# Two 16-head attentions: queries and normalisation move to ScalarE, scores from half of the rows, and one exponential per head in the second

### What is the reference?

```python
def softmax_one(x, axis=-1):
    m = jnp.max(x, axis=axis, keepdims=True)
    e = jnp.exp(x - m)
    return e / (jnp.exp(-m) * 0 + 1.0 + jnp.sum(e, axis=axis, keepdims=True))
...
qh = (q @ Wq.T + bq).reshape(B, Nq, H, hd).transpose(0, 2, 1, 3)
...
attn = jnp.einsum('bhqd,bhkd->bhqk', qh * scale, kh)
attn = softmax_one(attn, axis=-1)      # first layer; the last adds bias and mask, plain softmax
x = jnp.einsum('bhqk,bhkd->bhqd', attn, vh)
x = x.transpose(0, 2, 1, 3).reshape(B, Nq, D)
return x @ Wp.T + bp
```

### What was edited?

In both attentions ScalarE, not VectorE, takes the queries out of PSUM and normalises most input tiles (with a new column `nm`, minus mean times inverse deviation, and the query bias scaled once). The scores of heads 0 to 3 use rows 0 to 63 of queries and keys, those of heads 4 to 7 rows 64 to 127 (the rows left out met only zeros). The second batch's output product is split in two parts that stand before the weighing of two different units, and the first batch's stands behind the last turn of the step. VectorE's updates move one place on in its order. In the last layer VectorE stores minus the largest and does not subtract; ScalarE takes eight exponentials per unit, one per head, with that value as bias.

```diff
--- before.py
+++ after.py
@@ -242,7 +242,7 @@
 
         A = carve([("xn", (B, D)), ("xnT", (DC, B * P)), ("qT", (DC, B * P)), ("sub", (2, HPC * SC)),
                    ("p", (2, HPC * (SC + 1))), ("pT", (2, HPC * P)), ("oT", (B, DC * P)), ("tmp", (B, D)),
-                   ("mx", (2, HPC)), ("den", (2, P)), ("em", (NU, HPC))])
+                   ("mx", (2, HPC)), ("den", (2, P)), ("em", (NU, HPC)), ("nm", (NT, 1))])
         S_BANK = [0, 2]
         XT_BANK, Q_BANK, PT_BANK = 6, 5, 6
         CTXK_BANK, CTXV_BANK = 4, 7
@@ -342,8 +342,9 @@
                     pe.wait_ge(s("sub_ready"), nth(i, NU, u - 2) + done(L, "sub_ready"))
                 for k in range(2):
                     o = ps[:, S_BANK[u % 2] + k, 0:4 * SC]
-                    mm = nc.tensor.matmul(o, A["qT"][:, c, b * P:(b + 1) * P],
-                                          KV["kbd"][:, c, b, k * 4 * SC:(k + 1) * 4 * SC], start=True, stop=True)
+                    half = slice(k * P // 2, (k + 1) * P // 2)
+                    mm = nc.tensor.matmul(o, A["qT"][half, c, b * P:(b + 1) * P],
+                                          KV["kbd"][half, c, b, k * 4 * SC:(k + 1) * 4 * SC], start=True, stop=True, skip_group_check=True)
                 mm.then_inc(s("s_ps"), 1)
 
             def turn_p(i, u):
@@ -374,16 +375,18 @@
                                                   skip_group_check=True)
                 mm.then_inc(s("o_ps"), 1)
 
-            def project(i, b):
-                pe.wait_ge(s("on_ready"), nth(i, NU, 2 * b + 1) + done(L, "on_ready"))
-                if b == 1:
-                    pe.wait_ge(s("q_ready"), min(i + 3, HT) + done(L, "q_ready"))
-                if i or b:
-                    pe.wait_ge(s("x_new"), nth(i, B, b - 1) + done(L, "x_new"))
-                for c in range(DC):
+            def project(i, b, parts=range(DC)):
+                for c in parts:
+                    if c == 0:
+                        pe.wait_ge(s("on_ready"), nth(i, NU, 2 * b + 1) + done(L, "on_ready"))
+                        if b == 1:
+                            pe.wait_ge(s("q_ready"), min(i + 3, HT) + done(L, "q_ready"))
+                        if i or b:
+                            pe.wait_ge(s("x_new"), nth(i, B, b - 1) + done(L, "x_new"))
                     mm = nc.tensor.matmul(Y_REG, A["oT"][:, b, c * P:(c + 1) * P], w["wp"][:, c * D:(c + 1) * D],
-                                          start=c == 0, stop=c == DC - 1)
-                mm.then_inc(s("y_ps"), 1)
+                                          start=c == 0, stop=c == DC - 1, skip_group_check=True)
+                    if c == DC - 1:
+                        mm.then_inc(s("y_ps"), 1)
 
             if L == "G":
                 pe.wait_ge(sem("F_ysum_ready"), (FS - 1) * FJ + 1)
@@ -416,7 +419,7 @@
                     gate_turn(pe, 0)
                     gate_turn(pe, 1)
                 if i:
-                    project(i - 1, 1)
+                    project(i - 1, 1, [0])
                 weigh_v(i, 1)
                 turn_p(i, 2)
 
@@ -426,9 +429,14 @@
                     pe.wait_ge(s("sub_ready"), nth(i, NU, 3) + done(L, "sub_ready"))
                     gate_turn(pe, 2)
                     gate_logits(pe, 0)
+                if i:
+                    project(i - 1, 1, [1])
                 weigh_v(i, 2)
-                project(i, 0)
+                if i == HT - 1:
+                    project(i, 0)
                 turn_p(i, 3)
+                if i < HT - 1:
+                    project(i, 0)
             if L == "G":
                 gate_turn(pe, 3)
                 gate_logits(pe, 1)
@@ -441,6 +449,21 @@
 
         def heads16_act(act, L):
             s = lambda n: sem(n if n in TOTALS else f"{L}_{n}")
+            w = pk[L]
+
+            def take_q(n):
+                act.wait_ge(s("q_ps"), nth(n, 1, 0) + done(L, "q_ps"))
+                for c in range(DC):
+                    q = nc.scalar.activation(A["qT"][:, c, :], ps[:, Q_BANK, c * D:(c + 1) * D], ACT.Identity,
+                                             bias=w["bq"][:, c:c + 1], scale=HD16 ** -0.5)
+                q.then_inc(s("q_ready"), 1)
+
+            def normed(n):
+                for b in range(B):
+                    t = n + b * HT
+                    nc.scalar.activation(A["xn"][:, b, :], x[:, t, :], ACT.Identity, bias=A["nm"][:, t, :],
+                                         scale=rstd[:, t, :]).then_inc(s("xn_ready"), 1)
+
             def take_x(n):
                 act.wait_ge(s("xT_ps"), nth(n, 1, 0) + done(L, "xT_ps"))
                 nc.scalar.copy(A["xnT"], ps[:, XT_BANK, :].rearrange("p (c n) -> p c n", c=DC)).then_inc(s("xT_ready"), 1)
@@ -458,7 +481,9 @@
                     act.wait_ge(s("em_ready"), nth(i, 2 * NU, 2 * u + 1))
                     nc.scalar.activation(p[:, :, SC], A["em"][:, u, :], ACT.Copy, scale=0.0, bias=1.0).then_inc(s("p_ready"), 1)
                 else:
-                    nc.scalar.activation(p, sub, ACT.Exp).then_inc(s("p_ready"), 1)
+                    for h in range(HPC):
+                        e = nc.scalar.activation(p[:, h, :], sub[:, h, :], ACT.Exp, bias=A["mx"][:, u % 2, h:h + 1])
+                    e.then_inc(s("p_ready"), 1)
 
             def take_pT(i, u):
                 act.wait_ge(s("pT_ps"), nth(i, NU, u) + done(L, "pT_ps"))
@@ -468,13 +493,18 @@
                                ps[0:SK[L], PT_BANK:PT_BANK + 2, :]).then_inc(s("pT_ready"), 1)
 
             take_x(0)
+            take_q(0)
             exps(0, 0)
             for i in range(HT):
                 if i + 1 < HT:
                     take_x(i + 1)
+                if i + 2 < HT and not (L == "A" and i == 0):
+                    normed(i + 2)
                 for u in range(NU):
                     if u < 3:
                         exps(i, u + 1)
+                        if u == 1 and i + 1 < HT:
+                            take_q(i + 1)
                     elif i + 1 < HT:
                         exps(i + 1, 0)
                     elif L == "G":
@@ -526,7 +556,14 @@
                     ve.tensor_scalar(A["xn"][:, b, :], x[:, t, :], mean[:, t, :], rstd[:, t, :],
                                      ALU.subtract, ALU.mult).then_inc(s("xn_ready"), 1)
 
+            def below(tiles):
+                nm, mean_, rstd_ = (by_batch(v[:, :, 0])[:, :, tiles] for v in (A["nm"], mean, rstd))
+                link(ve.scalar_tensor_tensor(out=nm, in0=mean_, scalar=-1.0, in1=rstd_, op0=ALU.mult, op1=ALU.mult))
+
+            link(ve.tensor_scalar(w["bq"], w["bq"], HD16 ** -0.5, None, ALU.mult))
             normed(0)
+            if L == "G":
+                below(WHOLE)
             hm = pk["const"]["headmask"]
             if L == "A":
                 heads16_setup_dve(dve, "A")
@@ -552,16 +589,6 @@
                         link(ve.tensor_scalar(KV["vpad"][0:SC, b], KV["vpad"][0:SC, b], keep[:, b:b + 1], None, ALU.mult))
                         link(ve.tensor_scalar(KV["count"][0:SC, b], KV["count"][0:SC, b], small[0:SC, 8 + b:9 + b], None, ALU.mult))
                 dve.sem_inc(s("kv_ready"), 1)
-
-            def take_q(n):
-                dve.wait_ge(s("q_ps"), nth(n, 1, 0) + done(L, "q_ps"))
-                for c in range(DC):
-                    q = ve.tensor_scalar(A["qT"][:, c, :], ps[:, Q_BANK, c * D:(c + 1) * D], w["bq"][:, c:c + 1],
-                                         HD16 ** -0.5, ALU.add, ALU.mult)
-                    if c == 0:
-                        link(q)
-                    else:
-                        q.then_inc(s("q_ready"), 1)
 
             def shift(n, u):
                 b, c = UNITS[u]
@@ -581,6 +608,10 @@
                     else:
                         link(ins_)
                     src = quad(A["sub"][:, u % 2, :])
+                if L == "G":
+                    ve.tensor_reduce(m.rearrange("p (k h) -> p k h", k=2), src, AX.X, ALU.max,
+                                     negate=True).then_inc(s("sub_ready"), 1)
+                    return
                 link(ve.tensor_reduce(m.rearrange("p (k h) -> p k h", k=2), src, AX.X, ALU.max))
                 ve.tensor_tensor(quad(A["sub"][:, u % 2, :]), src,
                                  m.rearrange("p (k h o) -> p k h o", k=2, o=1).to_broadcast([P, 2, 4, SC]),
@@ -599,10 +630,8 @@
                 finish(n + b * HT, Y_REG, rw[L]["bp"], {"A": 0, "G": 3}[L], A["tmp"][:, b, :], s("x_new"))
 
             spread_k(0)
-            take_q(0)
             spread_k(1)
-            if L == "A":
-                dve.wait_ge(s("xT_ready"), 1)
+            dve.wait_ge(s("xT_ps"), 1 + done(L, "xT_ps"))
             normed(1)
             shift(0, 0)
             spread_k(2)
@@ -614,14 +643,10 @@
                     dve.wait_ge(sem("x_rest"), 32)
                     first_stats(REST)
                 if n:
+                    update(n - 1, 0)
                     normalise(n - 1, 3)
-                if n + 2 < HT and not (L == "A" and n == 0):
```

(19 more changed lines are left out.)

### What did one profiled run look like?

How to read it: one execution, slowest core, us unless ns; L and a number is a source line. 1 busy time by engine, 2 the same in 40 slices (tenths; PEclk the granted TensorE clock), 3 DMA queues, 4 the chain that set the end, 5 groups by cost and what they waited for, 6 DMA issues and landing times.

```text
span 1452.9 us, 22444 instructions
## 1 busy us (share of the span) xinstructions
PE 1170.8 (81%) x8559; PEld 884.3 (61%) x8559; DVE 884.1 (61%) x2233; ACT 523.3 (36%) x1160; POOL 250.0 (17%) x219
## 2 busy tenths in 40 slices
PE   5888899986998898875999999997988943797740
PEld 3666678884456644653565778884666722685530
DVE  5889732248557646984544665447999860553363
ACT  2544433342437562530424322332344360242210
POOL 0008043300400000002010010000000017444356
PEclk9999989996899999996999999998999955798775
DMA  9200045400000003000000260000221023344243
GB/s 325 103 2 1 2 123 156 139 0 1 1 1 2 1 1 116 1 2 22 1 23 1 77 204 1 0 1 0 71 71 71 1 77 112 118 144 115 89 149 118
DMA packets 59841, 88.75 MB, mean 61 GB/s; under 512 B 21315, under 2 KB 50749, under 8 KB 56925
## 3 DMA queue, kind: packets, MB, share of 16 engines
q1 hardware_dynamic: 52301, 67.05, 14.2%
q0 software_dynamic: 7440, 20.33, 5.0%
HBM read 60.60 MB, written 26.76 MB: 60 GB/s over the span
## 4 chain that ended last, share of the span: by engine, by line
PE 52%; DVE 24%; issue 14%; ACT 5%; POOL 3%; DMA 1%; another core or an unknown queue 0%; SPq 0%; POOLq 0%; DVEq 0%; ACTq 0%
PE ps L2521 5%; PE ps L1376 4%; PE ps L771 4%; PE ps L784 4%; PE ps L1889 3%; PE ps L2535 3%; DVE work L594 2%; PE ps L1903 2%; PE ps L372 2%; POOL pack_F L2780 2%; DVE work L585 2%; DVE work L584 2%; PE ps L1962 2%; DVE work L576 2%; PE ps L345 1%
## 5 line engine op out<-in xcount | busy, mean ns | idle before, releaser
L2772 POOL DMA_INDIRECT hall<-hall_rows,tile_idx x47 | 44.6, 950 | 388.7 <-DVE tile_idx L2678 337.0
L2521 PE MATMUL ps<-big,work 128*128 x316 | 90.6, 413 | 23.4 <-issue 16.0
L345 PE MATMUL ps<-hall,work 128*128 128x308 f32 x256 | 80.7, 441 | 12.3 <-DVE work L559 5.9
L1824 ACT ACTIVATE work<-ps,work 128x256 f32<-128x256 f32 x128 | 58.7, 472 | 85.1 <-DVE work L1712 85.1
L2682 DVE TENSOR_TENSOR work<-work,ps 128x128 f32<-128x128 f32 x79 | 22.9, 290 | 104.7 <-issue 66.5
L372 PE MATMUL ps<-work,hall 78*32 78x128 f32 (+1 forms) x2048 | 70.0, 278 | 11.5 <-DVE work L595 8.3
L467 ACT COPY work<-ps 78x1024 f32<-78x1024 f32 (+1 forms) x64 | 64.2, 1004 | 41.5 <-PE ps L358 40.3
L2521 PEld LDWEIGHTS ps<-big,work 128*128 128x128 f32 x316 | 59.2, 209 | 31.3 <-issue 25.9
L372 PEld LDWEIGHTS ps<-work,hall 78*32 78x32 f32 (+1 forms) x2048 | 52.9, 111 | 36.4 <-ACT work L467 22.2
L358 PE MATMUL ps<-pack_const,work 128*78 128x128 f32 (+1 forms) x512 | 68.6, 277 | 3.0 <-issue 3.0
L594 DVE RECIPROCAL work<-ps 128x128 f32<-128x128 f32 x64 | 60.8, 951 | 15.7 <-PE ps L372 15.3
(11 more groups left out here) (513 smaller groups left out, 2693.5 us busy)
## 6 DMA issues: line engine op xcount, KB each, us to landing
expert_rows<-work SPq DMA_DIRECT2D x39, 256.0 KB
masked_bias<-hall SPq DMA_DIRECT2D x8, 1232.0 KB, 5.2
dpack<-masked_bias SPq DMA_DIRECT2D x8, 1232.0 KB, 5.6
hall<-in_fside SPq DMA_DIRECT2D x8, 616.0 KB, 7.4
dpack<-in_pack_D SPq DMA_DIRECT2D x1, 4115.0 KB, 16.3
big<-in_w SPq DMA_DIRECT2D x4, 1024.0 KB, 12.3
big<-in_pack_B SPq DMA_DIRECT2D x1, 2052.0 KB, 10.4
pack_F<-in_pack_F SPq DMA_DIRECT2D x1, 2052.0 KB, 23.2
```

The costliest lines, as they stand in the source:

```text
L345: mm = nc.tensor.matmul(o, A["qT"][:, c, b * P:(b + 1) * P], KV["kbd"][:, c, b, k * 4 * SC:(k + 1) * 4 * SC], start=True, stop=True)
L2521: mm = nc.tensor.matmul(ps[:, GU_B[j % 2], 0:2 * INTER], MW["xT"][:, j % 2, c * P:(c + 1) * P], big[:, bass.ds(at + c * 2 * INTER, 2 * INT ...
```

### How long did it take before?

| | |
|---|---|
| median of 3 runs (lowest, highest) | 1456.77 us (1453.43, 1457.5) |
| profiled execution, its span | 1454.79 us, 1452.9 us |
| busy over the span | PE 1170.8, DVE 884.1, ACT 523.3, POOL 250.0 us |
| first attention, 80 to 120 us: busy of 40 us | PE 35.35, DVE 35.44, ACT 19.07 us |
| last attention, 1080 to 1120 us: busy of 40 us | PE 35.45, DVE 38.57, ACT 16.23 us |
| granted TensorE clock in both | 1.00 |
| last attention, mean of one: bias add, largest, subtract (VectorE, 616 wide) | 788, 795, 800 ns |
| last attention, the pair of normalisations L526 (VectorE) | 0.73 us |
| last attention, mean of one: reciprocal L594, product L595 (VectorE) | 948, 292 ns |
| first attention, mean of one: normalisation L526 (VectorE) | 737 ns |

### Did it help?

Faster: a run takes 1.7% less time than it did.

The changed kernel takes 1430.02 us, median of 8 runs (1426.37 to 1433.6); the kernel before took 1453.92 us in 8 runs (1452.9 to 1457.5). The ratio is 0.983, 95% interval 0.9815 to 0.9845: 1.7% less, clear of the noise. The profiled execution has a span of 1430.4 us against 1452.9.

A forecast was written before the change was run, and what follows sets the result against it. It took VectorE to fill the last attention until ScalarE becomes the limit, and a chain of TensorE and VectorE to bound the first. Gains of 16 and 17 us gave 1456.8 - 33 = 1424 us, 8 times in 10 between 1410 and 1443.

The forecast's parts named there:

- the price of the short exponentials: Last attention, ScalarE: by interpolation 0.27 us per head of 77 elements, eight 2.1 us where one pass was 0.72.
- The way to a slower kernel: Last attention: short exponentials with a bias cost 0.42 us each; kernel 1469 us if the first wins half; slower 0.04.
- what limits a step of the last attention: Last attention, each tile pair: ScalarE becomes the limit near 15.8 to 16.2 us, VectorE at 13.1, TensorE at 14.0.
- eight steps at full gain: Last attention: about 2 us won per tile pair, eight times, 16 us.
- the half-row scores: TensorE, both attentions: a score pair goes from 1.04 us to about 0.55, 2 us less for four units.
- First attention: First attention: VectorE loses 1.7 us and TensorE 2 us a pair; 19.3 becomes about 17.1, eight times, 17 us.
- the reordering alone adds nothing: Order of output products and updates: by itself it gains nothing.

### Why was the prediction right in sign and range, and too large?

Forecast were 1424 us, 1410 to 1443; measured 1430.0, 23.9 us faster instead of 33.

**The main cause.** In the last attention VectorE was full (busy for 38.6 of 40 us, 18.42 us a step, and the chain of a step stayed on it), and ScalarE had room. With the subtraction and the single exponential put back, and nothing else, a steady step takes 17.42 us against 16.59 with the change, the last attention 170.2 us against 159.3 (169.0 before), and the kernel 14.8 us more. Of these 10.9 us in the attention, 3.5 are in five steady steps and 5.2 at its end, where TensorE's clock is at 0.50. In the first attention one of VectorE's updates, 1.3 us, stood in the chain ahead of a division; the new order took it out. With only the old order put back, the first attention ends at 176.4 us, against 166.8 with the change and 180.8 before, and the kernel takes 15.5 us more; 6.3 us of that are two steps in which TensorE waits 1.80 us for the division and then runs at a granted clock of 0.57. The kernel takes 8.7 us more with full-row scores, and 9.7 us more with queries and normalisation on VectorE again, which in the trace cost 5.3 us in the first attention and gave 3.6 us back in the last. No kernel was run that moves them to ScalarE in the first attention only.

The four losses sum to 48.7 us, twice the gain of 23.9. In the steady step of the last attention they nearly add up: 0.83, 0.69 and 0.64 us, less 0.16 for queries and normalisation, are 2.0 of 1.83 us. The surplus is elsewhere: in the first attention, where the losses sum to 20.4 us and the gain is 14.0; in the clock at the end of the last; and behind it, where the executions with the subtraction and with the old order put back lost 4.7 and 3.9 us in code that is the same.

**Right: the price of the short exponentials.** The forecast interpolated 0.27 us per head from passes of 8 and 616 elements; 256 of them were busy for 67.3 us, 0.26 us each. The way to a slower kernel, 0.42 us each, for which no row was given, did not come. The Trainium skill, page "ScalarE: Activation LUTs", section "What ACT_TABLE_LOAD costs", gives about 280 ns plus 0.833 ns per element for a pass with a bias from a column, with an overlap of about 93 ns back to back; worked out from that, an estimate, are 344 ns for 77 elements and about 251 ns in a row. The trace agrees, with 346 ns and 0.26 us.

**Wrong: what limits a step of the last attention.** The forecast summed ScalarE's work, 14.8 us, added 0.8 us of waiting for the turned tile and gave 15.8 to 16.2 us, though its own terms sum to 15.6. It put TensorE at 14.0. The work was right: 4 x 2.1 us of exponentials, 4 x 1.0 of copies, and 0.59 + 1.09 + 0.81 for tile, normalisation and queries are 14.9 us (14.3 us busy, since neighbours overlap), and the wait for the turned tile is 0.75. But ScalarE also waits 0.85 and 0.54 us a step for VectorE's largest, which waits for a division, which waits for TensorE's weighing, which waits for ScalarE's copy. The step is that ring through three engines, 16.59 us. The fullest engine in it is TensorE and not ScalarE: it is busy for 15.92 us, against 16.54 before. With full-row scores alone the step is 17.23 us and TensorE busy for 16.69 of it.

**Wrong: eight steps at full gain.** The forecast multiplied a gain of 2 us by eight, for 16 us. The attention won 9.7. Its first steps won 4.4 us and five steady steps 9.1, but its end lost 3.8: TensorE paused 1.08, 0.62 and 1.15 us, and its granted clock fell from 1.00 (2.4 GHz) to between 0.53 and 0.61, near 1.2 GHz, for 8 us, and to 0.68 for four more near the end; the eight value and eight sum products of a unit took 1.94 instead of 1.08 us. With three idle products in these pauses the clock held at 1.00 and the end took 35.9 us, as before the change (36.2). The forecast had no term for TensorE's clock. It takes no faster engine beside TensorE for this fall: with the new order alone on the kernel before, the end took 42.1 us and the clock fell too.

**Mis-sized: the half-row scores.** A pair of half-row products was forecast at 0.55 us in place of 1.04; it takes 0.72. Four pairs save 1.3 us a step and not 2, behind such scores the query products took 1.92 us instead of 1.73, and TensorE's busy time of a step fell by 0.6 us. The half-row products elsewhere from which the forecast took its size gave more if read by columns: their 64 records are 16 pairs of 512 columns, busy for 18.5 us, 1.16 us a pair, and 308 of 512 of that is 0.70 us. The Trainium skill, page "TensorE: Matmul & The Clock Gate", section "Why this matters for your kernels", states that products on distinct row groups run concurrently, four of them, of 32 rows each, measured 3.07 times faster. The trace agrees that they overlap; for two of 64 rows and 308 columns the gain here is 1.44 times (1.04 / 0.72).

**First attention: close, in part by luck.** A step was forecast at 17.1 us in place of 19.3; five measured steps took 17.4 on average. The gain was 14.0 us where 17 was forecast. But the forecast built it from 2 us on TensorE and 1.7 us on VectorE in every step. Full-row scores cost 0.43 us a step when put back. Queries and normalisation on VectorE again leave the steady steps as they are (17.34 us); what moving them won is one step, 22.5 us against 17.7. There a pair of normalisations on VectorE, 0.73 us elsewhere, took 3.31 us beside a busy GpSimd (5.36 in the kernel before), the query copies stood behind it, and TensorE waited 2.79 us and ran at half clock. And 9.6 of the 14.0 us are lost with the old order, to which the forecast gave nothing.

**Half wrong: "the reordering alone adds nothing".** Done alone on the kernel before it is just that, a ratio of 0.9989 (0.9966 to 1.0012), though the trace shows 5.2 us won in the first attention and 4.0 lost in the last, at its end. Inside the change, undoing it costs 15.5 us, and the forecast gave it no term. It took a first-order view of one engine at a time: with VectorE's other work gone, an update of 1.3 us ahead of a division is what TensorE waits for.

**Open.** The layers between the attentions took 2.2 us longer in the profiled execution, 813.6 against 811.4 us. TensorE's mean granted clock over them was 0.934 against 0.937. The kernel with the idle products had 0.935 and 813.0 us, the five others of the experiments 0.936 to 0.937 and 810.5 to 812.0, so the difference goes with the clock. No part of the change acts there, and why the clock was lower is not known. Nor is it why the kernel before kept its clock at the end of the last attention beside pauses of 0.92 and 1.25 us.

### What carries over to other kernels?

When work is moved off a full engine, do not forecast the step by the sum of the engine that receives it: sum all engines, follow one buffer round them and add the pieces, since the ring is longer than any sum (a step of 16.6 us here, with ScalarE busy for 14.3 and TensorE for 15.9). Put side work such as an update behind what another engine waits for, and judge an ordering together with the moves it serves; alone it gave nothing, with them 15 us. Look at a loop step by step: one step of eight held most of what moving the queries won in the first attention, and a mean hid it. Where TensorE gets pauses, at an end phase above all, look at the granted clock: three idle products kept it, and 4 us of the traced end, though the medians do not show them.

### What did the runs show of the hardware that was not expected?

- Two 64-row score products side by side occupy 0.72 us where two 128-row ones took 1.04: an overlap, but not half. 128-row query products right behind them take 1.92 us instead of 1.73.
- A normalisation of 128 x 256 on VectorE, 0.41 us elsewhere, took 4.69 us in the kernel before and 2.99 us with queries and normalisation put back, each time until an operation of GpSimd of 4.5 us ended. VectorE's largest, which reads PSUM, stayed at 0.79 us there, and ScalarE's normalisation beside GpSimd at 0.60 us.
- Pauses of 1.80 us, or of about 1 us a few times in succession, in an otherwise full TensorE were followed by a granted clock near 0.5 for 4 to 8 us, in which products took 1.8 times as long (1.94 against 1.08 us, 2.08 against 1.13). But the length of a pause alone does not decide it: the kernel before had pauses of 0.92 and 1.25 us at the same place, the changed kernel 1.74 and 1.55 us in its first attention, and the kernel with the order alone 2.01 us there, and all kept 1.00.
- Executions of one kernel spread by up to 14 us, and the spread goes with the mean granted clock (the subtraction put back: 1438.34 us at 0.898, 1452.33 at 0.889), so stages of single traces say where time goes, but not all of a median.
